# Expert w2 splitting in a fused attention and mixture-of-experts kernel: another order on ScalarE and GpSimd

**Profiler page.** One profiled execution on the slowest core, in us unless ns is written; L12 is line 12 of the kernel. 1 busy time (PEld: TensorE's weight loads), 2 busy tenths in 40 slices (PEclk: granted clock), 3 DMA queues, 4 the chain that ended last, 5 costly groups with the idle time before them and its releaser, 6 DMA issues.

```text
span 187.7 us, 3855 instructions
## 1 busy us (share of the span) xinstructions
PE 173.9 (93%) x1344; PEld 166.4 (89%) x1344; DVE 131.4 (70%) x391; ACT 113.0 (60%) x271; POOL 118.0 (63%) x141
## 2 busy tenths in 40 slices
PE   7999997999999999789999999899999999999580
PEld 7988996899999997579999899799999999999570
DVE  0569999999889797664766573859959789443820
ACT  3348975687877766414546928872956929549000
POOL 5260895488696685675300986999397393883652
PEclk9969999999999999999999999999999999999997
DMA  5899986211311313764993256446758284061010
GB/s 175 217 395 358 277 275 228 86 58 58 119 58 56 114 62 114 225 263 125 291 378 149 80 171 216 151 165 256 248 182 299 45 322 161 3 223 46 3 68 28
DMA packets 23716, 31.67 MB, mean 169 GB/s; under 512 B 2584, under 2 KB 20505, under 8 KB 23696
## 3 DMA queue, kind: packets, MB, share of 16 engines
q1 hardware_dynamic: 20960, 26.38, 42.6%
q0 software_dynamic: 1648, 4.24, 6.6%
q10 hardware_dynamic: 1088, 0.79, 1.4%
HBM read 23.02 MB, written 8.55 MB: 168 GB/s over the span
## 4 chain that ended last, share of the span: by engine, by line
PE 76%; DVE 7%; ACT 6%; POOL 4%; issue 3%; DMA 2%; POOLq 1%; SPq 0%; DVEq 0%; ACTq 0%
PE banks_v L601 7%; PE banks_o L671 7%; PE banks_v L608 7%; PE banks_v L602 7%; PE bank_q L608 4%; PE bank_pT L601 4%; PE bank_q L601 4%; PE bank_q L602 4%; PE bank_pT L608 4%; PE bank_pT L602 4%; PE bank_s L608 3%; PE bank_s L602 3%; PE bank_s L601 3%; PE bank_xT L608 2%; PE bank_xT L601 2%
## 5 line engine op out<-in xcount | busy, mean ns | idle before, releaser
L547 POOL TENSOR_TENSOR w_low<-w_in_sb,w_high 128x1024 fp32r<-128x1024 f32 x14 | 34.8, 2503 | 9.2 <-ACT w_high L937 9.1
L564 POOL DMA_INDIRECT out<-y,goal x16 | 19.9, 1243 | 7.3 <-issue 3.6
L671 PE MATMUL banks_o<-v_sb,pT 128*128 128x266 f32 x64 | 16.7, 398 | 0.3 <-ACT pT L905 0.3
L491 POOL DMA_INDIRECT slots<-row,slot x14 | 14.2, 1012 | 4.2 <-issue 2.6
L601 PE MATMUL banks_v<-w_high,h_high 128*128 128x256 f32 x64 | 16.0, 287 | 0.8 <-issue 0.8
L1293 DVE TENSOR_TENSOR w_low<-w_in_sb,w_high 128x1024 fp32r<-128x1024 f32 x12 | 15.6, 1303 | 1.3 <-ACT w_high L931 1.3
L937 ACT ACTIVATE w_high<-w_in_sb 128x1024 fp32r<-128x1024 f32 x16 | 16.2, 1048 | 0.0
L602 PE MATMUL banks_v<-w_high,h_low 128*128 128x256 f32 x64 | 15.7, 283 | 0.0
L931 ACT ACTIVATE w_high<-w_in_sb 128x1024 fp32r<-128x1024 f32 x14 | 14.7, 1056 | 0.2 <-DMA w_in_sb<-in_L_ffn_w 0.2
L554 POOL TENSOR_SCALAR var_g<-ss_g 128x2 f32<-128x2 f32 x8 | 2.3, 289 | 19.7 <-ACT pT L1003 12.9
L601 PE MATMUL bank_pT<-w_high,h_high 128*128 128x256 f32 x56 | 14.0, 287 | 0.5 <-issue 0.5
(11 more groups left out here) (246 smaller groups left out, 638.7 us busy)
## 6 DMA issues: line engine op xcount, KB each, us to landing
w_in_sb<-in_L_ffn_w SPq DMA_DIRECT2D x8, 1024.0 KB
w_in_sb<-in_L_ffn_w SPq DMA_DIRECT2D x16, 512.0 KB, 3.4
sl<-slots SPq DMA_DIRECT2D x9, 266.0 KB, 6.5
slots<-empty SPq DMA_DIRECT2D x8, 266.0 KB, 8.1
out<-row SPq DMA_DIRECT2D x7, 256.0 KB, 2.2
sl<-in_x SPq DMA_DIRECT2D x4, 256.0 KB, 6.7
sl<-in_x SPq DMA_DIRECT2D x2, 512.0 KB, 9.3
table_in<-in_tables SPq DMA_DIRECT2D x1, 294.0 KB, 5.9
```

What stands on the lines that cost most here:

```text
L491: nc.gpsimd.indirect_dma_start(slot_rows, bass.IndirectOffsetOnAxis(ap=slot_of(i)[:, t:t + 1].bitcast(u32), axis=0), row_of(i)[:, t, :], N ...
L547: nc.gpsimd.tensor_tensor(w2_low[e % 2][:, half, :], w2_in_sb[:, half, :], w2_high[e % 2][:, half, :].bitcast(f32), ALU.subtract).then_inc ...
L564: nc.gpsimd.indirect_dma_start(out_rows, bass.IndirectOffsetOnAxis(ap=goal[j][:, c:c + 1].bitcast(u32), axis=0), y[j][:, c, :], None, boun ...
L671: step = nc.tensor.matmul(ps_o[:, t, 0:VW], pT[:, c, t * P:(t + 1) * P], v_sb[i % 2][:, c, 0:VW], start=c == 0, stop=c == 1)
```

**Starting point.**

| | before |
|---|---|
| time, median of 3 | 190.64 us (188.62 to 190.68) |
| profiled execution, its own time | 189.53 us |
| its span | 187.7 us |
| mean granted TensorE clock | 0.984 of full speed |
| TensorE busy | 173.9 us (93%) |
| VectorE / ScalarE / GpSimd busy | 131.4 / 113.0 / 118.0 us |
| chain that ended last: TensorE / VectorE / ScalarE / GpSimd | 76% / 7% / 6% / 4% |

**Computes.**

```python
x = x + conv(_ln_c(x))                       # the attention
t = t + ffn(_ln_t(t))
# in ffn, for each of E = 8 experts, C = 256 slots, m = 256, F = 1024:
dispatched = jnp.einsum('szfc,szm->zfcm', dispatch, xr)
h = jax.nn.relu(jnp.einsum('ecm,emh->ech', di, w1))
eo = jnp.einsum('ech,ehm->ecm', h, w2)
out = jnp.einsum('szfc,zfcm->sm', combine, eo)
```

**Patch.** ScalarE rounds the upper half of the second expert's w2 before that expert's first relu and the lower half after it, where it rounded both after the fourth relu; GpSimd takes the two halves in that order, and its wait now counts roundings rather than naming the half. For the last expert ScalarE rounds both halves right behind the last relu, where the second came after the exponentials of expert 6 and the squares of expert 7; and GpSimd takes its low half ahead of the slot powers of expert 7.

```diff
@@ -541,8 +541,8 @@
 
             def split_w2(e, parts):
 
-                for h in parts:
-                    pool.wait_ge(w2_high_ready, 2 * e + h + 1)
+                for n, h in enumerate(parts):
+                    pool.wait_ge(w2_high_ready, 2 * e + n + 1)
                     half = w2_half[h]
                     nc.gpsimd.tensor_tensor(w2_low[e % 2][:, half, :], w2_in_sb[:, half, :], w2_high[e % 2][:, half, :].bitcast(f32),
                                             ALU.subtract).then_inc(w2_low_ready[h], 1)
@@ -567,7 +567,7 @@
 
             split_w2(0, [0])
             slot_rstd(0)
-            split_w2(1, range(2))
+            split_w2(1, (1, 0))
 
             for j in range(2):
                 pool.wait_ge(x2_stored[j], 16 * (B // 2 - j))
@@ -575,8 +575,12 @@
             scatter_y(0)
             slot_rstd(1)
             for e in range(1, E - 1):
-                slot_rstd(e + 1)
-                split_w2(e + 1, range(2) if e + 2 < E else [0])
+                if e + 2 < E:
+                    slot_rstd(e + 1)
+                    split_w2(e + 1, range(2))
+                else:
+                    split_w2(e + 1, [0])
+                    slot_rstd(e + 1)
                 scatter_y(e)
             scatter_y(E - 1)
 
@@ -1028,10 +1032,12 @@
             slot_squares(0)
             gathered_T(1)
             slot_exps(0)
-            hidden(1, [0, 1])
+            split_w2(1, [1])
+            hidden(1, [0])
+            split_w2(1, [0])
+            hidden(1, [1])
             gathered_T(2)
             hidden(1, [2, 3])
-            split_w2(1)
             slot_squares(1)
             for e in range(1, E - 1):
                 hidden(e + 1, [0, 1, 2])
@@ -1042,10 +1048,11 @@
                     gathered_T(e + 2)
                     split_w1(e + 2, [1])
                 else:
-                    split_w2(e + 1, [0])
+                    split_w2(e + 1)
                 slot_exps(e)
                 slot_squares(e + 1)
-                split_w2(e + 1, range(2) if e + 2 < E else [1])
+                if e + 2 < E:
+                    split_w2(e + 1)
             slot_exps(E - 1)
```

**Forecast.** The prediction took TensorE's matmuls, with three holes, to bound the kernel from about 108 us on; 0.47 + 0.82 + 1.91 = 3.2 us off 190.64 gave about 187.4 us, range 186.0 to 189.2 us.

**Outcome.** The kernel now needs 2.5% less time.

The changed kernel takes 185.51 us (median of 10, 184.73 to 186.99) against 190.72 us before (median of 10, 188.62 to 193.72). The ratio is 0.9751 with a 95% interval of 0.971 to 0.9791: faster by 2.5%, or 4.75 us of 190.72 (4.0 to 5.5 us). The medians of all executions differ by 5.2 us; the ratio is taken from the fast ones alone and leaves out two of before, 192.24 and 193.72 us, that were in a slower state.

The account below looks back on a forecast made before the run.

Parts of the forecast that it names:

- Which holes close, and why: TensorE's holes before the second, third and last experts' output products (0.47, 0.82, 1.91 us) go, GpSimd's low parts ending earlier.
- A hole costs its idle time (0.47 + 0.82 + 1.91 = 3.2 us): Closing TensorE's holes ahead of the second, third and last experts' output products saves their idle times, 3.2 us together.
- The 1.91 us goes; behind it the tail stays.: TensorE's 1.91 us idle time ahead of the last expert's output product vanishes; what follows it stays unchanged.
- The sum: The three TensorE holes together take 3.2 us off 190.64 us, giving about 187.4 us.
- The way to over 2% that was named: Work slowed when GpSimd and VectorE run together is on the path: another 0.9 us, 186.5 us; over 2% faster 0.23.
- Late landing of w2, the way to no gain: Second expert's w2 halves land late, ScalarE holds the relus behind them, TensorE loses about 3 us: 190.7 us.

**Why the prediction was wrong in size and right in direction.**

The prediction was 187.4 us, 3.2 us less than before, within 186.0 to 189.2; the kernel took 185.51 us, 0.9751 of before (0.971 to 0.9791). The main cause of the gain is that three holes in TensorE's work closed, ahead of the output products of the second, the third and the last expert, which before were waits for GpSimd's low parts of w2. The stretch with the two early holes became 1.75 us shorter and the one with the last hole 2.13 us, while the three experts between them took 35.85 us in both traces. On top of that comes what the last hole did to TensorE's clock in many executions, about 1.1 us (0.4 to 1.8).

- *Which holes close, and why.* Right. The low parts of the second expert ended at 101.75 us instead of 107.84 (forecast: about 101) and the last expert's at 171.69 instead of 176.11 (forecast: by 173.5). With the second expert's part alone the kernel was at 0.9911 of before and both early holes were gone; with the last expert's part alone it was at 0.9894.
- *A hole costs its idle time (0.47 + 0.82 + 1.91 = 3.2 us).* Too small. The three together cost 3.88 us between fixed points of the traces, about 0.23 us more for each hole: start to start, the last hole lost 2.14 us for its 1.91 us of idle.
- *"The 1.91 us goes; behind it the tail stays."* This is the step that failed. The last expert's product behind the hole was taken at full clock, as the one trace of before showed it, so the hole was priced at its idle time alone. In two other traces of kernels that kept the hole (one with the second expert's part alone, one with only ScalarE's new order for the last expert) the granted clock went from 1.00 to 0.50 (2.4 to 1.2 GHz) after TensorE had stood idle for 1.9 us and worked again for 1.3 to 1.5 us; matmuls came 0.215 us apart instead of 0.12 for some 3.3 us, and the product took 1.5 us longer. Filling the hole with 16 useless matmuls, with the wait left in place, brought the kernel before to 0.9944 (0.9908 to 0.998), 1.1 us faster, and the kernel with only the second expert's part from 0.9911 to 0.9825 (0.9799 to 0.9851). The Trainium skill, "TensorE: Matmul & The Clock Gate", section "What's actually happening", says that the clock has only a half and a full level, set by how busy TensorE has been; the rows agree, with 0.50 and 1.00 and mixtures only where a stretch spans a change.
- *The sum.* 1.75 + 2.13 + 1.1 = 5.0 us, against 4.75 measured (4.0 to 5.5). By what the fill saved, the base of 190.64 us had the fall in some executions, while the profiled one (189.53 us) had not; so holes read from that trace could not add up to the whole gain. The fastest executions, 188.62 and 184.73 us, differ by 3.9 us, as much as the three holes cost between the fixed points; at 184.73 us the mean granted clock was 0.997, and another execution of before, 188.50 us, had 0.996. In how many executions of the kernel before the clock falls behind the last hole was not counted: 1.1 of 1.5 us makes it about seven in ten, an estimate as rough as the 1.1 us (0.4 to 1.8).
- *The way to over 2% that was named* was that the slow GpSimd operation (3.36 us, elsewhere 2.4) mattered on the path. The outcome came, but not by that: with ScalarE's new order alone that operation took 2.37 us, and the kernel was at 1.0027 of before (0.9989 to 1.0064).
- *Late landing of w2, the way to no gain.* It did not come: the second expert's relus kept their distance (1.45 us, before 1.44), and both roundings of the last expert ran back to back, 2.00 us. A loss of about 3 us there would also have given 190.4 us, not the 190.7 that was written.

Of the last expert's part GpSimd's order does the work: with it alone the kernel was at 0.9889 (0.981 to 0.9968) and only 0.05 us of the 2.13 remained. ScalarE's order adds room: VectorE's half ends 0.43 us ahead of TensorE's next matmul with it (172.77 to 173.20 us), 0.27 us without (173.45 to 173.72).

**What to carry to other kernels.**

Price a hole in a matmul stream between two fixed points on either side of it, not by its idle time, and look at the granted clock behind it in more than one trace: a gap of 1.9 us near the end cost 2.1 us, and in some executions 1.5 us more. If the profiled execution is faster than the median (here 189.53 against 190.64 us), what it lacks may sit in the very place that a change removes. When a wait cannot be removed, filling it with idle matmuls is a cheap test of how much of its cost is clock, and may be a gain by itself.

**What the runs showed of the hardware.**

- A gap of about 1.9 us in TensorE's work was followed by a fall of the granted clock to half in two of three traces: 1.96 and 1.86 us with the fall, 1.91 us without. The gaps of about 0.45 and 0.8 us were not followed by one in any of the five traces that have them. The gap is not the only thing that goes with a fall: in the traces of before and after the clock was also at 0.50 for over 3 us between 10 and 16 us, where TensorE's last gaps had been 0.19 and 0.34 us (before) and 0.68 and 0.34 us (after). The trace with the second expert's part alone has gaps of 0.28 and 0.34 us in that place and no fall. What decides between executions stays open.
- VectorE and GpSimd held each other up when both subtracted out of SBUF, and whichever began second paid. Before, VectorE began at 172.66 us and took its usual 1.23 us while GpSimd, from 172.75, took 3.36 (alone 2.37). After, GpSimd began first, at 169.27 us, and took 2.42, and VectorE's half took 2.60 instead of 1.23, ending 1.08 us behind GpSimd's:

```profile
170.17 2.60 DVE L1279 TENSOR_TENSOR w_low<-w_in_sb,w_high 128x1024 fp32r<-128x1024 f32 x1 [1.20 <-ACT w_high L941]
```

The Trainium skill, "SBUF — State Buffer", section "SBUF: two separate sides", says that the two share a pair of ports as an exclusive lock, held for the whole instruction by the one that starts first; the rows agree. It cost nothing here, since TensorE was free only at 173.20 us.
